# The attention convolution in two column tiles, one group of work earlier, and a product of the turn one group later

## The chip, the cores and the metric

The kernel runs on one core of a Trainium2 chip. The time is the device time of one execution in microseconds (us); a single profiled execution gives the trace. Its engines are named PE (TensorE, matrix products; PEld is its weight load), DVE (VectorE), ACT (ScalarE), POOL (GpSimd) and SP (SyncE, which issues the DMAs here). Each engine runs its own instruction stream in order, and the streams meet at semaphores.

## The reference

`x` has 32 images of 64 channels of 28x28. Two blocks follow one another, each behind a group normalisation over pairs of channels, and each result is added to its input.

```
x = x + L0(gn(x))      # sign(x) tiled 4 times, 3x3 grouped conv with sign(w1), bn, relu,
                       # 3x3 grouped conv with sign(w2), bn, weighted sum of 4 branches, relu(. + gn(x))
x = x + L1(gn(x))      # m = masks resized to 28x28; mid = gn(x) * m
                       # atten = sigmoid(conv7x7([mean_c(mid), max_c(mid), m]))
                       # out = mid * atten; instance norm; relu(5 * (gamma * out + beta))
```

The change touches only L1: the mean and the maximum over the channels, the 7x7 convolution over these three planes, and the sigmoid behind it.

## The kernel before

**Tiling.** Two images fill the 128 partitions (2 x 64 channels), 784 pixels in the free dimension. There are 16 such pairs, `t` = 0 to 15. The loops of all engines run over a step `k` = 0 to 15, as a software pipeline written out by hand: in step `k` the first block works on pair `k` (and prepares `k + 1`), the second block on older pairs. There is no planner; the order in each engine's program is the order of the text, and every dependence is a semaphore.

**TensorE in a step** (from line 1155): `conv2(k, 0)` (second 3x3 convolution, first half of the rows, L1006, 36 products in four 64x64 tiles), `conv1(k + 1, 0)` (first convolution for the next pair, L985, 18 products in two row tiles), `turn(k - 2, 0)`, `conv2(k, 1)`, the group means `group_1` (L945) and `group_2` (L953), `conv1(k + 1, 1)`, `attention(k - 3)`, `mix(k, 0)` and `mix(k, 1)` (L1025, 24 products in two column tiles), `turn(k - 2, 1)`, `turn(k - 2, 2)` and `join(k + 2)` (L967).

**The turn** (L1046) multiplies the masked image `o` by an identity with two extra columns, which puts the pixels on the partitions, so that VectorE can reduce over the channels: the maximum in `reduce_chunks` (L755), and the mean, which the extra columns give, as a copy (L757). An image pair has 7 chunks of 4 rows; `turn(t, 0)` and `turn(t, 1)` do three each, `turn(t, 2)` one. Parts 0 and 2 go to the bank `small[1]`, part 1 to `small[0]`. Results land in `red`, which has two buffers, one for each group of two pairs.

**The attention convolution** (L1060) runs once for two pairs, when `t` is odd, so in the even steps `k` from 4 on. It is 9 products in float32, each issued as two instructions: the weights are `red`, 112 partitions by 28 columns, the moving operand is `band`, 112 by 112. It accumulates 28x112 in columns 392 to 503 of `small[1]`, the same bank as the turn's part 0. The sigmoid (L576, ScalarE) writes `att_s`; `store_attention` (SyncE) puts it into memory and `load_attention` reads it back, spread over the channels, for `attend` (L430, GpSimd). The last two pairs get it through TensorE instead (`spread_attention`, L1079).

**VectorE in a step** (from line 883): statistics of `o` for pair `k - 6`, `split_sums(k, 0)` (L725), `stats_x1(k - 1)` (L646, behind `add_x(k - 1)` on GpSimd, L435), `reduce_chunks(k - 2, 0)`, `gates(k + 1, 0)` (L699, L702, L705), `split_sums(k, 1)`, `terms1`/`terms2`, `gates(k + 1, 1)`, statistics of later input pairs, `finish_block(k)` (L733), `reduce_chunks(k - 2, 1)` and `(k - 2, 2)`. The second `gates` writes what `conv2(k + 1, 0)` of the next step reads.

**ScalarE in a step** (from line 613): `round_sums2(k, 0)` (L550), `move_back(k, 0)` (L557), `round_sums1(k + 1, 0)` (L531, L542), `last_relu(k - 7)` (L586), `round_sums2(k, 1)`, `move_back(k, 1)`, `round_sums1(k + 1, 1)`, `sigmoid(k - 3)`, `sign_x(k + 2)` (L510), `normalise2(k - 1)` (L569), `pack_signs(k + 2)` (L525), `relu_block(k)` (L563).

**GpSimd** (from line 474) goes through `add_x`, `attend`, `scale3`, `last_sum`, `power2`, `mask_column` and `make_u` (L415), which multiplies by the mask and lets the turn start. **SyncE** (from line 322) issues in step `k` the loads of the mask, `store_attention(k - 3)`, in even steps `load_attention` for two pairs, and `store_out(k - 7)`, each behind its wait.

**Behind the loop** TensorE does `attention(13)`, the turn of pair 14, `keep_clock(8)` (products on a zero tile, L1068), `group_2(15)`, more of `keep_clock`, the turn of pair 15, `attention(15)` and `spread_attention`.

## Time and profile before

| what | us |
|---|---|
| median of 3 runs | 260.57 (258.95 to 261.13) |
| profiled execution | 262.13 |
| its span in the trace | 260.3 |
| PE busy, matrix products | 226.2 (87%) |
| DVE busy | 224.4 (86%) |
| ACT busy | 187.2 (72%) |
| POOL busy | 169.4 (65%) |

The profiled execution took 1.56 us more than the median; 1.83 us of it lie outside the span. The trace gives every instruction's start and duration from the start of the span. Busy shares are means over stages that differ: the start with its loads (to about 45 us), the loop in its steady form (steps 3 to 14, 57.3 to 210.3 us), and the end, in which GpSimd and ScalarE finish the last pairs. In the steps an even one is longer than an odd one, for the attention convolution is in the even ones.

### The profile page before, as it was taken

What the parts mean: (1) busy time and instruction counts of PE and PEld (TensorE: products, weight loads), DVE (VectorE), ACT (ScalarE), POOL (GpSimd) and SP (SyncE); (2) the same over time, 40 slices, a digit from 0 to 9 for tenths busy, and PEclk for the clock granted to TensorE, in tenths of its full rate; (3) what the DMA queues carried; (4) which work ended last, traced back from release to release, by engine and by line L of the source; (5) the groups of instructions that cost most, each with busy time, mean ns of one, the idle gap of its engine ahead of it and who ended that gap; (6) DMA issues with size and microseconds to landing.
All of it is one profiled execution on the core that took longest, in us unless ns stands there. A gap on an engine that the chain in (4) does not pass through costs nothing.

```text
span 260.3 us, 7041 instructions
## 1 busy us (share of the span) xinstructions
PE 226.2 (87%) x2693; PEld 145.3 (56%) x2693; DVE 224.4 (86%) x535; ACT 187.2 (72%) x228; POOL 169.4 (65%) x242
## 2 busy tenths in 40 slices
PE   8789887979999999998999999999999998577640
PEld 3356544555666566655665666557565666335630
DVE  4899899899999999999999999999899997565181
ACT  3966777878878987797979897989798863351311
POOL 4458121553526557498958797979697868889842
PEclk9999999999999999999999999999999999779555
DMA  6999604202010602241225122521342044141114
GB/s 201 373 289 400 236 13 125 70 0 64 3 63 16 176 0 64 83 107 65 64 73 178 62 64 74 180 75 56 105 146 95 31 140 152 58 154 62 62 62 185
DMA packets 11975, 28.81 MB, mean 111 GB/s; under 512 B 2230, under 2 KB 3383, under 8 KB 11943
## 3 DMA queue, kind: packets, MB, share of 16 engines
q1 hardware_dynamic: 11797, 28.37, 33.4%
q8 instruction: 21, 0.34, 0.5%
q14 instruction: 11, 0.09, 0.1%
q10 hardware_dynamic: 146, 0.01, 0.0%
HBM read 21.76 MB, written 6.61 MB: 109 GB/s over the span
## 4 chain that ended last, share of the span: by engine, by line
DVE 41%; PE 22%; issue 11%; POOL 10%; DMA 7%; ACT 6%; SPq 1%; POOLq 0%; DVEq 0%
DVE bnst L646 9%; DVE big L702 7%; PE big L1006 6%; PE big L985 6%; DVE RD L725 5%; POOL X L435 4%; DVE acc L733 3%; DVE S L705 3%; PE small L1046 3%; PE big L1079 3%; DVE gate L699 3%; DMA o<-in_w 2%; PE small L1060 2%; POOL o L415 2%; DVE red L755 2%
## 5 line engine op out<-in xcount | busy, mean ns | idle before, releaser
L1006 PE MATMUL big<-S,w2t 64*64 64x392 f16 x1152 | 55.3, 332 | 5.0 <-DVE S L705 4.9
L985 PE MATMUL big<-E,w1t 64*128 64x392 f16 x576 | 54.5, 331 | 1.3 <-DVE w1t L800 1.1
L1006 PEld LDWEIGHTS big<-S,w2t 64*64 64x64 f16 x1152 | 30.7, 106 | 24.7 <-DVE S L705 9.0
L985 PEld LDWEIGHTS big<-E,w1t 64*128 64x128 f16 x576 | 25.5, 94 | 23.6 <-issue 5.4
L1025 PE MATMUL big<-RD,wa 128*64 128x392 f16 x384 | 35.0, 330 | 3.2 <-issue 3.2
L1046 PE MATMUL small<-cs,o 128*112 128x130 f32 x224 | 33.6, 291 | 4.7 <-POOL o L415 2.2
L415 POOL TENSOR_TENSOR o<-o,mask_b 128x784 f32<-128x784 f32 x15 | 27.8, 1853 | 13.0 <-ACT o L569 10.3
L435 POOL TENSOR_TENSOR X<-X,acc 128x784 f32<-128x784 f32 x15 | 27.7, 1849 | 11.6 <-ACT acc L563 11.6
L1046 PEld LDWEIGHTS small<-cs,o 128*112 128x112 f32 x224 | 26.8, 179 | 15.0 <-issue 8.1
L646 DVE BATCH_NORM_STATS2 bnst<-X 128x6 f32<-128x392 f32 x64 | 32.9, 555 | 1.9 <-POOL X L435 1.1
L705 DVE SCALAR_TENSOR_TENSOR S<-big,thr,gate 128x784 f16<-128x784 f32 (+1 forms) x32 | 32.3, 1011 | 1.1
L586 ACT ACTIVATE o<-o,bi,sc 128x784 f32<-128x784 f32 x16 | 16.5, 1032 | 23.3 <-POOL sc L450 23.3
L407 POOL TENSOR_TENSOR r<-ve,mhalf 128x1 f32<-128x1 f32 x16 | 10.4, 648 | 35.0 <-DVE ve L675 34.6
L550 ACT ACTIVATE round<-big 128x784 f16<-128x784 f32 x32 | 26.1, 815 | 9.6 <-PE big L1006 9.6
L725 DVE SCALAR_TENSOR_TENSOR RD<-round,big 128x784 f16<-128x784 f16 x32 | 30.4, 950 | 1.8 <-ACT round L550 1.8
L1025 PEld LDWEIGHTS big<-RD,wa 128*64 128x64 bf16 x384 | 22.7, 109 | 13.9 <-issue 6.6
L702 DVE SCALAR_TENSOR_TENSOR big<-first,big 128x784 f32<-128x784 f16 (+1 forms) x32 | 30.2, 944 | 0.0
L531 ACT ACTIVATE round<-big 128x784 f32<-128x784 f32 x32 | 26.3, 821 | 4.9 <-PE big L985 4.8
L557 ACT ACTIVATE RD<-round 128x784 f16<-128x784 f16 x32 | 27.4, 857 | 1.0
L430 POOL TENSOR_TENSOR o<-o,att_b 128x784 f32<-128x784 f32 x14 | 26.6, 1903 | 0.8 <-DMA att_b<-attention_rows 0.8
L542 ACT ACTIVATE first<-round 128x784 f16<-128x784 f32 x30 | 25.7, 857 | 1.0
L455 POOL TENSOR_TENSOR o<-o,X 128x784 f32<-128x784 f32 x13 | 24.0, 1846 | 0.0
(130 smaller groups left out, 354.7 us busy)
## 6 DMA issues: line engine op xcount, KB each, us to landing
X<-in_x SPq DMA_DIRECT2D x16, 392.0 KB, 11.8
mask_b<-mask_rows SPq DMA_DIRECT2D x32, 196.0 KB, 4.0
out<-o SPq DMA_DIRECT2D x16, 392.0 KB, 2.4
att_b<-attention_rows SPq DMA_DIRECT2D x28, 196.0 KB, 3.7
o<-in_w SPq DMA_DIRECT2D x3, 576.0 KB, 7.2
o<-in_masks SPq DMA_DIRECT2D x1, 512.0 KB, 10.2
band<-in_band SPq DMA_DIRECT2D x1, 441.0 KB, 9.7
cs<-in_cst SPq DMA_DIRECT2D x1, 399.0 KB, 9.3
```

The source lines that it names most:

```text
L415: pool.tensor_tensor(o[:, t, :], o[:, t, :], mask_b[:, t % 2, :], ALU.mult).then_inc(u_ready, 1)
L430: pool.tensor_tensor(o[:, t, :], o[:, t, :], att_b[:, t % 2, :], ALU.mult).then_inc(o_ready, 1)
L435: pool.tensor_tensor(X[:, t, :], X[:, t, :], acc0[:, t % 2, :], ALU.add).then_inc(x1_ready, 1)
L557: act.activation(RD[:, t % 2, hh, 0, :], round2[:, hh, :], ACT.Copy, bias=-BASE).then_inc(whole2, 1)
L646: dve.bn_stats(bnst[:, n, t, i, :], src[:, HALF * i:HALF * (i + 1)]).then_inc(stats[n], 1)
L702: dve.scalar_tensor_tensor(ps, first[:, q, at:HW], -IMG, ps, ALU.mult, ALU.add).then_inc(parted1, 1)
L705: dve.scalar_tensor_tensor(inside(S2[:, t % 2, q, :], row, H - row), ps.rearrange("p (h w) -> p h w", w=W), thr[:, q:q + 1], gate0[:, q, a ...
L725: dve.scalar_tensor_tensor(RD[:, t % 2, hh, 1, :], round2[:, hh, :], BASE, sums(f"c2_{hh}"), ALU.subtract, ALU.subtract).then_inc(split, 1)
L985: mm = pe.matmul(acc[:, LOW + HALF * hh:LOW + HALF * (hh + 1)], w1t[64 * hh:64 * hh + 64, q, s, :], window(RH * hh, s // 3, s % 3, E[64 * ...
L1006: mm = pe.matmul(acc[64 * q:64 * q + 64, LOW + HALF * r:LOW + HALF * (r + 1)], w2t[64 * r:64 * r + 64, s, 64 * q:64 * q + 64], window(RH * ...
L1025: mm = pe.matmul(big[SLOT["y"]][64 * i:64 * i + 64, at:at + HALF], wa[:, i, r, n, :], RD[:, t % 2, hh, i, HALF * r:HALF * (r + 1)], start= ...
L1046: mm = pe.matmul(small[1 - n % 2][0:CP, at:at + P + 2], o[:, t, CP * j:CP * (j + 1)], cs[:, K_ID:K_ID + P + 2], start=True, stop=True)
```

## The change

- The attention convolution is cut into two column tiles. Each of the 9 products becomes two of half the columns (56 of 112), with the same weights `red`; their results go to partitions 0 to 27 and 32 to 59 of the same 56 columns of `small[1]`. The semaphore comes behind the last.
- The sigmoid becomes two activations of 28x56, one for each tile, and comes earlier in ScalarE's step: behind `round_sums1(k + 1, 0)`, ahead of `last_relu`.
- TensorE does `attention(k - 3)` where `turn(k - 2, 0)` was, and `turn(k - 2, 0)` behind `conv1(k + 1, 1)`, ahead of `mix`.
- VectorE does `reduce_chunks(k - 2, 0)` behind `terms2(k - 1)` instead of ahead of `gates(k + 1, 0)`.
- The waits follow: `attention(t)` waits for the three reductions of its own pair only; the turn's part 0 waits for the last sigmoid, since it writes that bank next, and its part 2 no longer does.

```diff
--- before.py
+++ after.py
@@ -63,6 +63,9 @@
 
 AT_GROUP = 496
 AT_ATT = 392
+
+AT_SIDES = 2
+AT_COLS = CP // AT_SIDES
 
 
 def wait(eng, sem, count):
@@ -203,6 +206,9 @@
 
         def group2_at():
             return small[0][:, AT_GROUP:AT_GROUP + 2]
+
+        def att_at(g):
+            return small[1][32 * g:32 * g + 4 * NJ, AT_ATT:AT_ATT + AT_COLS]
 
         x_in = [sem(f"x_in{t}") for t in range(NT)]
         w1_in = [sem(f"w1_in{q}") for q in range(2)]
@@ -573,7 +579,9 @@
                 if has(t) and t % 2:
                     act.wait_ge(att_done, t // 2 + 1)
                     wait(act, att_stored, t // 2 * 16)
-                    act.activation(att_s[:, :], small[1][0:4 * NJ, AT_ATT:AT_ATT + CP], ACT.Sigmoid).then_inc(sigm, 1)
+                    for g in range(AT_SIDES):
+                        s = act.activation(att_s[:, g * AT_COLS:(g + 1) * AT_COLS], att_at(g), ACT.Sigmoid)
+                    s.then_inc(sigm, 1)
 
             def repeat_picks():
                 act.wait_ge(cst_rest, 16)
@@ -615,12 +623,12 @@
                 move_back(k, 0)
                 if has(k + 1):
                     round_sums1(k + 1, 0)
+                sigmoid(k - 3)
                 last_relu(k - 7)
                 round_sums2(k, 1)
                 move_back(k, 1)
                 if has(k + 1):
                     round_sums1(k + 1, 1)
-                sigmoid(k - 3)
                 sign_x(k + 2)
                 normalise2(k - 1)
                 pack_signs(k + 2)
@@ -888,7 +896,6 @@
                 stats_x1(k - 1)
                 if k == 1:
                     keep_mask_rows()
-                reduce_chunks(k - 2, 0)
                 if has(k + 1):
                     gates(k + 1, 0)
                 if k == 0:
@@ -900,6 +907,7 @@
                 if k in BATCH_STEP:
                     terms1(BATCH_STEP[k])
                 terms2(k - 1)
+                reduce_chunks(k - 2, 0)
                 if has(k + 1):
                     gates(k + 1, 1)
                 for t in X_MID.get(k, ()):
@@ -1034,13 +1042,11 @@
                     pe.wait_ge(u_ready, t + 1)
                     wait(pe, var1, 3)
                     wait(pe, pooled, t * 3)
-                    if t == NT - 2:
-                        pe.wait_ge(sigm, t // 2)
+                    wait(pe, sigm, t // 2)
                 elif n == 1:
                     wait(pe, var2, t + 1 if t == 14 else min(t + 2, NT))
                 else:
                     pe.wait_ge(pooled, t * 3 + 1)
-                    wait(pe, sigm, t // 2)
                 for j in range(3 * n, min(3 * n + 3, NJ)):
                     at = (j - 3 * n) * (P + 2)
                     mm = pe.matmul(small[1 - n % 2][0:CP, at:at + P + 2], o[:, t, CP * j:CP * (j + 1)],
@@ -1050,17 +1056,19 @@
             def attention(t):
                 if not has(t) or t % 2 == 0:
                     return
-                pe.wait_ge(pooled, t * 3 + (4 if t < NT - 3 else 3))
+                pe.wait_ge(pooled, t * 3 + 3)
                 pe.wait_ge(var1, 3)
                 pe.wait_ge(mask_col, t + 1)
                 if t == 1:
                     pe.wait_ge(band_in, 16)
                 for m in range(9):
                     c, dj = m // 3, m % 3
-                    mm = pe.matmul(small[1][0:4 * NJ, AT_ATT:AT_ATT + CP],
-                                   red[:, t // 2 % 2, c, dj:dj + NJ, :].rearrange("p j b -> p (j b)"),
-                                   band[:, m * CH:(m + 1) * CH, :].rearrange("p k w -> p (k w)"),
-                                   start=(m == 0), stop=(m == 8))
+                    for g in range(AT_SIDES):
+                        k0 = m * CH + g * CH // AT_SIDES
+                        mm = pe.matmul(att_at(g),
+                                       red[:, t // 2 % 2, c, dj:dj + NJ, :].rearrange("p j b -> p (j b)"),
+                                       band[:, k0:k0 + CH // AT_SIDES, :].rearrange("p k w -> p (k w)"),
+                                       start=(m == 0), stop=(m == 8))
                 mm.then_inc(att_done, 1)
 
             def keep_clock(n, bank):
@@ -1161,7 +1169,7 @@
                     group_1(2)
                 if k == 1:
                     turn_mask()
-                turn(k - 2, 0)
+                attention(k - 3)
                 conv2(k, 1)
                 if k == 1:
                     pe.wait_ge(mask_rows, 2)
@@ -1172,7 +1180,7 @@
                     conv1(k + 1, 1)
                 if k == 0:
                     resize_mask_w()
-                attention(k - 3)
+                turn(k - 2, 0)
                 for hh in range(2):
                     mix(k, hh)
                 turn(k - 2, 1)
```

## Rows read from the trace of the kernel before

**Rows 1.** The page, part 2: granted TensorE clock in 40 slices of 6.5 us, in tenths.

```profile
PEclk9999999999999999999999999999999999779555
```

**Rows 2.** Windows, steps 8, 12, 13, 14: length; PE, PEld, DVE, ACT, POOL busy; PE clock.

```profile
122.20:134.80 12.60, 12.36 (x156) 7.95 (x148) 12.39 (x30) 10.44 (x13) 10.60 (x13) 1.00 0.12 34
...
172.40:185.50 13.10, 13.08 (x168) 8.54 (x168) 12.76 (x27) 10.85 (x14) 11.04 (x13) 1.00 0.12 34
...
185.50:197.50 12.00, 11.40 (x151) 7.13 (x150) 10.72 (x25) 11.44 (x14) 9.09 (x13) 1.00 0.50 169
...
197.50:210.30 12.80, 12.76 (x166) 8.40 (x166) 12.45 (x26) 9.96 (x13) 10.56 (x13) 1.00 0.11 35
```

**Rows 3.** Timeline, VectorE, steps 3 and 11: start, duration, line; in brackets idle before, releaser.

```profile
66.87 0.42 DVE L699 TENSOR_SCALAR gate<-first,thr 128x784 f16<-128x784 f16 x1 [0.37 <-ACT first L542]
...
164.30 1.04 DVE L646 BATCH_NORM_STATS2 bnst<-X 128x6 f32<-128x392 f32 x2 [0.31 <-POOL X L435]
```

**Rows 4.** Timeline of step 8, TensorE, ScalarE and VectorE.

```profile
124.69 0.92 PE L1046 MATMUL small<-cs,o 128*112 128x130 f32 x6
...
125.54 1.72 PE L1006 MATMUL big<-S,w2t 64*64 64x392 f16 x36
...
127.82 1.70 PE L985 MATMUL big<-E,w1t 64*128 64x392 f16 x18
...
129.46 1.91 PE L1060 MATMUL small<-band,red 112*28 112x112 f32 x18
...
130.42 0.86 ACT L542 ACTIVATE first<-round 128x784 f16<-128x784 f32 x1
...
131.29 2.18 PE L1025 MATMUL big<-RD,wa 128*64 128x392 f16 x24
...
131.48 0.42 DVE L699 TENSOR_SCALAR gate<-first,thr 128x784 f16<-128x784 f16 x1
```

**Rows 5.** Timeline of step 8, VectorE: the reduction that moves, and what follows it.

```profile
127.37 0.51 DVE L755 TENSOR_REDUCE red<-small 112x6 f32<-112x384 f32 x1
...
127.87 0.41 DVE L699 TENSOR_SCALAR gate<-first,thr 128x784 f16<-128x784 f16 x1
```

**Rows 6.** Groups of instructions by shape: matrix products in four, two and one tile.

```profile
L1006 PE MATMUL big<-S,w2t 64*64 64x392 f16 x1152 | 55.3, 332 | 5.0 <-DVE S L705 4.9
...
L1025 PE MATMUL big<-RD,wa 128*64 128x392 f16 x384 | 35.0, 330 | 3.2 <-issue 3.2
...
L1060 PE MATMUL small<-band,red 112*28 112x112 f32 x144 | 15.3, 260 | 0.9 <-DVE red L757 0.9
```

**Rows 7.** Timeline, step 12 and start of 13: ScalarE, VectorE, TensorE.

```profile
181.12 0.86 ACT L542 ACTIVATE first<-round 128x784 f16<-128x784 f32 x1
...
182.01 0.42 DVE L699 TENSOR_SCALAR gate<-first,thr 128x784 f16<-128x784 f16 x1
...
185.51 1.72 PE L1006 MATMUL big<-S,w2t 64*64 64x392 f16 x36
```

**Rows 8.** Timeline, step 15, GpSimd.

```profile
211.52 1.85 POOL L435 TENSOR_TENSOR X<-X,acc 128x784 f32<-128x784 f32 x1 [0.54 <-ACT acc L563]
...
214.18 1.85 POOL L430 TENSOR_TENSOR o<-o,att_b 128x784 f32<-128x784 f32 x1 [0.81 <-DMA att_b<-attention_rows]
```

**Rows 9.** Timeline behind the loop: ScalarE, TensorE and GpSimd.

```profile
223.37 0.24 ACT L576 ACTIVATE att_s<-small 28x112 f32<-28x112 f32 x1
...
223.75 1.92 PE L1046 MATMUL small<-cs,o 128*112 128x130 f32 x12 [2.21 <-POOL o L415]
...
230.57 0.57 POOL L407 TENSOR_TENSOR r<-ve,mhalf 128x1 f32<-128x1 f32 x1 [0.63 <-DVE ve L675]
...
241.57 1.04 ACT L586 ACTIVATE o<-o,bi,sc 128x784 f32<-128x784 f32 x1 [4.55 <-POOL sc L450]
...
242.52 0.24 ACT L576 ACTIVATE att_s<-small 28x112 f32<-28x112 f32 x1
```

**Rows 10.** Windows of one microsecond behind the loop.

```profile
225.00:226.00 1.00, 0.68 (x4) 0.35 (x2) 0.96 (x4) 0.00 (x0) 1.00 (x1) 0.50 0.05 13
```


## Prediction, made before the change was run

> **What bounds the kernel now.** I read the page first, for the stages. The granted TensorE clock is at its full level, 2.4 GHz, up to the last seven slices and falls there, to 1.2 GHz in the end [rows 1]. So in the loop a product costs what its row says, and only behind the loop does the clock have to be watched.
>
> Next the windows, one for each step of the loop. In step 8 DVE is busy 12.39 of 12.60 us and PE 12.36: two engines that are both full. In step 14, which like 12 has no input statistics left for DVE, PE is busy 12.76 of 12.80 and DVE 12.45. In step 13, an odd one without the attention convolution, DVE is busy 10.72 of 12.00 and PE 11.40 [rows 2]. The timeline tells how the two hold each other: in step 8 ScalarE ends `first` at 130.42 + 0.86 = 131.28, and DVE takes up its gates at 131.48 [rows 4]. DVE is bound by its own order there, with 0.20 us of slack toward PE. In step 12 `first` ends at 181.98 and the gates start at 182.01: no slack [rows 7]. Up to about step 11 DVE sets the pace, and each delay of it stays. Gain can come only from what it waits for: 0.37 us in step 3 for `first`, 0.31 us in step 11 for the sum on POOL [rows 3]. From step 12 on, PE and DVE take turns.
>
> Behind the loop the chain of waits goes over POOL: the attention rows land late, so that `attend(10)` starts at 214.18 after 0.81 us of waiting [rows 8], and from there POOL's queue runs almost closed to the last scale that the last but three `last_relu` needs (241.57, after 4.55 us of waiting); the sigmoid for the last two pairs stands behind it at 242.52 [rows 9].
>
> **The change, part by part.**
>
> *The convolution's length.* Now 18 instructions take 1.91 us [rows 4]; one is 0.26 long [rows 6], so they follow one another every (1.91 - 0.26) / 17 = 0.097 us. After, there are 36 with half the columns. No row shows such a pair in float32. The nearest rows are the tiled products: in two column tiles 24 of 0.33 us take 2.18 [rows 4, 6], one every 0.080, in four tiles 36 take 1.72, one every 0.040. Both are the columns' time divided by the tiles. By that law half the columns in two tiles give 0.024 us and a length of 0.26 + 35 x 0.024 = 1.1 us. The shortest interval that any row shows is 0.040, which gives 1.66. Without any concurrency it is 0.0485 and 1.96, and if an instruction costs what it costs now, 0.097 and 3.66. I take 0.032, between the law and the shortest interval shown, as the rows of tiles are nearest: 1.4 us.
>
> The Trainium skill has a rule against this (TensorEngine Tiling (Array Packing), "Instruction Overhead"): a matmul has a fixed overhead of about 60 cycles, so one must not take the tiling factor from a dimension that is already small. Halving 112 columns goes toward that; by a strict reading the time would be that of the slower rival below. No row here shows products of 56 columns at full clock.
>
> *The order on PE.* In the even steps 4 to 14 the convolution takes the place of the turn's part 0, which holds 125.54 - 124.69 = 0.85 us [rows 4]. So `conv2(k, 1)` starts 1.38 - 0.85 = 0.53 later. What this costs is read behind it. `conv2(8, 1)` ends near 127.2, `conv1(9, 1)` starts at 127.82 [rows 4], and the group mean between takes half of that gap; the other 0.3 is a wait for DVE's statistics. With the 0.20 before the gates, slack is 0.5: step 8, and step 6, which repeats the pattern, lose nothing. Steps 4 and 10, with terms of a batch on DVE, have 0.8. Step 12 has 0.03 [rows 7], so DVE's gates come 0.50 later; but step 13 holds 1.28 us of idle DVE [rows 2], which takes this up. PE itself goes from the second `conv1` to `conv2(13, 0)` with 0.85 instead of 1.86 before `mix`, so the 185.51 [rows 7] doesn't move out. Step 14 has no odd step with room behind it before the end: +0.50.
>
> In the odd steps the turn leaves the place before `conv2(k, 1)` and the second `conv1` is done 0.85 earlier. DVE-bound steps keep none of it but the 0.37 of step 3 [rows 3]. The turn's part 0 then stands ahead of `mix`; where PE waited for S before the next step, it fills that wait.
>
> *The order on DVE.* The reduction takes 127.87 - 127.37 = 0.50 us [rows 5] and is done once either way. The gates that it stood ahead of are reached 0.50 earlier; in the odd steps `first` is ready about 0.45 before them, so some 0.05 of new waiting in each of steps 3, 5, 7, 9: +0.2. `terms2` comes 0.50 earlier, and with it `power2` and the queue on POOL behind it: the 0.31 in step 11 goes. In its new place the reduction waits for the turn behind `conv1(k + 1, 1)`; in step 8 that turn would end near 130.8 and DVE arrives at about 131. That is the tightest cover of the change: should the turn be late, `gates(k + 1, 1)`, the next `conv2` and the whole step are queued behind it.
>
> *ScalarE.* A second activation of 0.24 [rows 9], hidden in the loop (10.60 busy of 12.60 or less in the steps shown but 13 [rows 2]). The sigmoid now stands ahead of `last_relu` and `round_sums2(k, 1)`, but the convolution ends before ScalarE gets there: 124.69 + 1.38 = 126.1, against a `first` that was still being written then. The first sigmoid's table load moves with it, and meets slack in step 4.
>
> *DMAs.* `store_attention(11)` and the loads behind it in SP's queue leave some 4.5 us earlier, as the mask loads and stores behind them do, so the 0.81 of `attend(10)` [rows 8] goes. What is late next is `add_x(14)`, which ends at 211.52 + 1.85 = 213.37. In step 15 the turn's part 0 falls behind `group_2(14)`, which delays `mix` by 0.85 us; ScalarE takes up `relu_block(15)` only after `normalise2(14)`, which covers it.
>
> *Behind the loop.* The sigmoid of pair 13 ends at 223.61 and the turn of pair 14 starts at 223.75 [rows 9]: the second activation delays it, and over `group_2(15)` also `power2(15)`, which waits already (0.63 us [rows 9]). +0.25. The last sigmoid is bare: +0.25. The shorter convolution for pair 15 is worth nothing, as its sigmoid waits for POOL.
>
> *Sum.* Up to step 12: -0.37 - 0.31 + 0.2 = about -0.45. Step 14: +0.50, so the block of pair 14 ends at +0.05. `attend(10)` starts at about 213.5 instead of 214.18: -0.7. Tail +0.5. Together -0.2 us. The profiled execution (262.13, span 260.3) would become 261.9; it stood 1.56 above the median, and the median of 260.57 becomes 260.4.
>
> **The rivals.** About 1% (2.6 us) is what a measurement of this kernel can tell from no change.
>
> *The tiles do not run together (0.0485 each, 1.96 us).* Then 1.11 is added in each even step: 0.3 in steps 4 and 10, 0.6 in 6 and 8, 1.08 in 14, in sum +2.9 - 0.45 = +2.4 at pair 14's block. Less 0.7, plus 0.5: +2.2, 262.8. Against it speaks that the column tiles of `mix` overlap fully [rows 6]. Chance 0.12.
>
> *Slower: short instructions are bound by issue or weight loads.* In the even steps the convolution then stands between ScalarE's `first` and DVE's gates. The price grows with the length; it crosses +2.6 at about 2.05 us, an interval of 0.051. At 0.097 it adds 2.81 per even step: 2.0 in steps 4 and 10, 2.3 in 6 and 8, 1.5 in 12 (after the idle of 13), 2.8 in 14: 12.9 - 0.45 - 0.7 + 0.5 = +12.2, 272.8. For it: twice the instructions, each with a weight load and little to hide it. Against: 36 products with their loads already pass at 0.040 [rows 4]. Chance 0.14, most of it near the crossing.
>
> *Faster: both engines lose their waits.* If step 12 to 14 shed DVE's idle beyond some 0.3 a step (windows of 12, 13, 14: 37.90 - 35.93 = 1.97, so 1.07 [rows 2]) instead of gaining a stall, pair 14's block ends at -1.5; `attend(10)` gives 0.7 more; and if PE, kept busy later by the moved turn, does not fall to the half clock that it has at 225 [rows 10], `group_2(15)` comes in time and 0.63 goes, the two sigmoids hidden. -2.9: 257.7. Chance 0.17.
>
> **How the numbers follow.** Forecast 0.57: between intervals of 0.024 (step 14 +0.22, in all -0.5) and 0.040 (steps 6 and 8 +0.3 each, 14 +0.78: +0.7), so 260.1 to 261.3, and with the runs' own spread of about 1 us 259.2 to 262.2. The range to hold 8 in 10 takes in the tiles that don't overlap and the near part of the faster case: 257.8 to 262.8. Faster by over 1% 0.17, within 1% 0.57 + 0.12 = 0.69, slower 0.14.
>
> **What would show it.** The convolution's 36 instructions in 1.1 to 1.7 us; no DVE wait for `first` in step 3; waits of DVE for `first` of 0.2 to 0.8 in steps 12 and 14; `attend(10)` right behind `add_x(14)`; 0.5 us of sigmoid. Wrong would be: a DVE wait for the moved turn in many steps, a convolution over 2 us, steps 4 to 10 shorter by more than 0.2 us each (then PE, not DVE, had set the pace), or another clock behind the loop.

## The result, and the profile after

The change made the kernel slower. The median of 20 runs is 262.13 us against 260.88 for 20 runs of the kernel before; the ratio is 1.0067, with a 95% interval from 1.0043 to 1.0092, so about 1.75 us were lost (1.1 to 2.4). This ratio leaves out the executions of a slower state; over all executions the medians differ by 1.25 us. The forecast was a gain of 0.2 us.

The two profiled executions do not show this in their totals: 261.93 us after (span 260.1) against 262.13 before (span 260.3). The one of before stood 1.25 us above the median of its runs, the one of after 0.2 below. So the traces are compared stage by stage, and behind the loop with care, since the clock falls at other moments from one execution to the next.

The page of the kernel after, parts 1 and 2 (busy time, share, instructions; granted clock in 40 slices, which answers to [rows 1]):

```profile
PE 219.5 (84%) x2837; PEld 137.8 (53%) x2837; DVE 227.3 (87%) x535; ACT 187.8 (72%) x236; POOL 171.3 (66%) x242
...
PEclk9999999999999999999999999999999997997555
```

PE is relieved of 6.7 us (226.2 before), yet DVE is busy 2.9 us longer (224.4 before) with the same operations. The windows of steps 8, 12, 13 and 14 (columns as in [rows 2]) show the same shift:

```profile
121.90:134.50 12.60, 12.40 (x186) 7.81 (x186) 12.39 (x30) 10.61 (x14) 10.46 (x13) 1.00 0.36 109
172.00:185.00 13.00, 12.24 (x188) 7.71 (x187) 12.64 (x27) 11.94 (x16) 10.05 (x12) 1.00 0.32 98
185.00:197.30 12.30, 12.15 (x157) 7.26 (x155) 11.98 (x26) 10.90 (x14) 10.05 (x12) 1.00 0.33 114
197.30:209.60 12.30, 11.53 (x182) 7.36 (x182) 11.98 (x26) 10.37 (x15) 10.07 (x12) 1.00 0.34 93
```

In step 14 PE is now free for 0.77 us, and DVE, busy 11.98 of 12.30, is the fuller engine. Over steps 12 to 14 DVE's busy time is 36.60 us against 35.93 [rows 2], with no operation added; single steps can't be compared so, since the windows follow PE and DVE's work crosses their borders.

TensorE in step 8, in order of time (answers to [rows 4]):

```profile
125.30 1.08 PE L1068 MATMUL small<-band,red 112*28 112x56 f32 x36
126.31 1.72 PE L1014 MATMUL big<-S,w2t 64*64 64x392 f16 x36
```

The convolution is as short as the prediction's law of the tiles says (the columns' time divided by the tiles, 1.1 us): its 36 instructions take 1.08 us.

The clearest measure is the length of each step on DVE, from the start of `finish_block` in one step to its start in the next. The kernels that tell most are in this table (us); "loop" is the sum from step 3 to step 14.

| kernel | 3 | 4 | 5 | 6 | 7 | 8 | 9 | 10 | 11 | 12 | 13 | 14 | loop |
|---|---|---|---|---|---|---|---|---|---|---|---|---|---|
| before | 12.04 | 14.29 | 11.56 | 13.71 | 12.53 | 13.70 | 11.88 | 13.12 | 12.32 | 12.03 | 13.09 | 12.04 | 152.31 |
| after | 11.74 | 14.29 | 11.99 | 13.69 | 13.28 | 13.71 | 12.32 | 13.16 | 12.29 | 12.32 | 12.31 | 12.34 | 153.44 |
| `tiles_alone` | 12.03 | 14.30 | 11.56 | 13.71 | 12.54 | 13.71 | 12.03 | 13.12 | 12.25 | 12.04 | 12.26 | 12.03 | 151.58 |
| `order_alone_2` | 11.74 | 14.44 | 11.98 | 14.22 | 13.27 | 14.21 | 12.33 | 13.24 | 12.29 | 13.02 | 12.32 | 13.03 | 156.09 |
| `before_gate_early` | 12.03 | 14.29 | 12.00 | 13.70 | 13.03 | 13.69 | 12.59 | 13.10 | 13.17 | 12.57 | 13.20 | 12.59 | 155.96 |
| `after_half_attend` | 11.74 | 14.30 | 11.69 | 13.70 | 12.65 | 13.69 | 11.70 | 13.11 | 11.74 | 12.20 | 11.80 | 12.20 | 150.52 |

A second trace of the kernel before (`before_again`, 260.60 us, span 258.8) has the same steps to 0.02 us and a loop of 152.32: inside the loop a difference of 0.1 us is real. Outside it is not so: the two traces of this one kernel differ by 0.37 us ahead of the loop and by 1.17 behind it, and where the first has a granted clock of 0.50, from 225 to 231 us, the second has 1.00. So the loop lost 1.13 us: 1.62 in steps 5, 7 and 9, 0.59 in 12 and 14, less 0.30 in step 3 and 0.78 in step 13.

What got longer is one operation, the gate: `gate<-first,thr`, the first line of `gates(k + 1, 0)`. Timeline of the kernel after, step 9, VectorE:

```profile
139.54 1.04 DVE L654 BATCH_NORM_STATS2 bnst<-X 128x6 f32<-128x392 f32 x2
...
140.82 0.73 DVE L707 TENSOR_SCALAR gate<-first,thr 128x784 f16<-128x784 f16 x1
141.47 0.97 DVE L710 SCALAR_TENSOR_TENSOR big<-first,big 128x784 f32<-128x784 f16 x1
```

and GpSimd at the same time:

```profile
139.47 1.85 POOL L436 TENSOR_TENSOR o<-o,att_b 128x784 f32<-128x784 f32 x1
```

The same two operations in the kernel before:

```profile
140.12 0.51 DVE L755 TENSOR_REDUCE red<-small 112x6 f32<-112x384 f32 x1
...
140.62 0.41 DVE L699 TENSOR_SCALAR gate<-first,thr 128x784 f16<-128x784 f16 x1
```

```profile
138.85 1.85 POOL L430 TENSOR_TENSOR o<-o,att_b 128x784 f32<-128x784 f32 x1
```

Before, `reduce_chunks(k - 2, 0)` stood ahead of the gate and covered `attend`'s last half microsecond: the gate started 0.08 us before `attend` ended (140.70) and took 0.41. After, the gate is reached inside `attend` (to 141.32) and takes 0.73. The seven steps that have an `attend` of this kind (5, 7, 9, 11 to 14) all show it: 0.67 to 0.73 instead of 0.41, 2.03 us more in sum. Below, "held" means this: an operation's record is longer than usual because it ends only with GpSimd's. The groups by shape say the same in one line each, first after and then before:

```profile
L707 DVE TENSOR_SCALAR gate<-first,thr 128x784 f16<-128x784 f16 x30 | 14.2, 473 | 0.9 <-ACT first L548 0.7
```

```profile
L699 DVE TENSOR_SCALAR gate<-first,thr 128x784 f16<-128x784 f16 x30 | 12.5, 417 | 1.3 <-ACT first L542 1.2
```

The idle column does not betray such a cost, since the engine counts as busy. In step 7 a second small loss stands beside it: the moved reduction starts after 0.21 us of idle time, for no releaser that the trace shows.

```profile
119.04 0.56 DVE L763 TENSOR_REDUCE red<-small 112x6 f32<-112x384 f32 x1 [0.21 <-issue]
```

The Trainium skill (SBUF — State Buffer, "Who interferes with whom") has a reason for the hold: VectorE and GpSimd share one pair of SBUF ports, a `tensor_scalar` that enters a two-port mode takes it, and the second to come is blocked until the first is done; an operation with at most one SBUF input and outside these modes does not contend. The rows agree, but for the end: a blocked gate would take its 0.41 us from the release at 141.32, and this one ends at 141.55, as if part of it had been under way. They agree on the exception: the statistics of `X` at 139.54, which read one tensor, run beside the same `attend` in their usual 1.04 us. The ports themselves no run shows.

Behind the loop, GpSimd and ScalarE (answers to [rows 8, 9]):

```profile
214.21 1.83 POOL L436 TENSOR_TENSOR o<-o,att_b 128x784 f32<-128x784 f32 x1
```

```profile
241.06 1.04 ACT L594 ACTIVATE o<-o,bi,sc 128x784 f32<-128x784 f32 x1 [4.55 <-POOL sc L456]
242.12 0.42 ACT L583 ACTIVATE att_s<-small 28x56 f32<-28x56 f32 x2
```

`attend(10)` has no wait any more (0.81 before), but starts no earlier (214.21 for 214.18), as the longer loop has eaten the gain. The last sigmoid is 0.18 us longer.

### The profile page after: what moved, and what is told of

Read it like the earlier page. It is cut to its first block, busy times and chain, and to the rows that moved or that the text cites. A ratio compares the mean times of both kernels' runs of the same rounds, so it can differ in the third digit from the quotient of the medians.

```text
span 260.1 us, 7336 instructions
## 1 busy us (share of the span) xinstructions
PE 219.5 (84%) x2837; PEld 137.8 (53%) x2837; DVE 227.3 (87%) x535; ACT 187.8 (72%) x236; POOL 171.3 (66%) x242
## 4 chain that ended last, share of the span: by engine, by line
DVE 41%; PE 19%; issue 15%; POOL 10%; ACT 7%; DMA 5%; SPq 1%; POOLq 0%; DVEq 0%
DVE bnst L654 9%; DVE big L710 8%; DVE RD L733 7%; PE big L1014 5%; PE big L993 4%; POOL X L441 4%; POOL o L421 4%; PE big L1087 3%; PE small L1052 3%; DVE red L763 3%; DMA o<-in_w 2%; DVE S L713 2%; PE big L1033 2%; DVE gate L707 2%; DVE acc L741 2%
## 5 line engine op out<-in xcount | busy, mean ns | idle before, releaser
L1033 PE MATMUL big<-RD,wa 128*64 128x392 f16 x384 | 36.4, 341 | 0.3 <-issue 0.3
L1052 PEld LDWEIGHTS small<-cs,o 128*112 128x112 f32 x224 | 27.5, 183 | 15.1 <-issue 8.7
L413 POOL TENSOR_TENSOR r<-ve,mhalf 128x1 f32<-128x1 f32 x16 | 12.3, 766 | 31.4 <-DVE ve L683 30.7
L1033 PEld LDWEIGHTS big<-RD,wa 128*64 128x64 bf16 x384 | 21.3, 112 | 11.5 <-issue 0.7
L569 ACT ACTIVATE acc<-acc,b 128x784 f32<-128x784 f32 x16 | 15.2, 949 | 13.5 <-DVE acc L741 13.4
```

What stands on the lines that cost most here:

```text
L1033: mm = pe.matmul(big[SLOT["y"]][64 * i:64 * i + 64, at:at + HALF], wa[:, i, r, n, :], RD[:, t % 2, hh, i, HALF * r:HALF * (r + 1)], start= ...
L1052: mm = pe.matmul(small[1 - n % 2][0:CP, at:at + P + 2], o[:, t, CP * j:CP * (j + 1)], cs[:, K_ID:K_ID + P + 2], start=True, stop=True)
```

## The experiments

Each kernel was timed in alternation with the kernel before on the same chip, except where a single execution is stated. Beside the loop, two parts of the trace are used: from `attend(10)` to `attend(13)`, and from there to the end of the span.

**1. The tiles alone.** The kernel before with `att_at`, the two column tiles and the two activations, and the old order.

> The kernel before with the two column tiles and the two activations alone; every order as before. Port theory (VectorE's f16 gates operation is held by GpSimd's attend, because the moved reduction no longer stands ahead of it): gates stay at a mean of 0.42 us, and the convolution's 1.08 instead of 1.91 us shortens steps 12 and 14: ratio to before 0.994 to 0.999. Sigmoid theory (the second activation and its place cost the time): ratio 1.002 or more. End-of-loop theory (the turn behind group_2(14) lets the clock fall): no such fall here, ratio as in the port theory.

Measured: ratio 1.0057 (1.0018 to 1.0096). The loop is 0.73 us shorter, nearly all in step 13 (13.09 to 12.26), which follows the full PE of step 12 [rows 2]. It is lost behind the loop, where `attend(10)` waits 1.05 us for its rows and the end (from `attend(13)`) takes 22.94 instead of 22.63. So the tiles are not what made the loop longer, and they aren't a gain by themselves either.

**2. The order alone.** After with whole products and one activation:

```diff
-AT_SIDES = 2
+AT_SIDES = 1
```

> The changed kernel with the convolution and the sigmoid whole, all orders as changed. If the order is what costs the loop: 153.4 us or more, up to 154.5, since the whole convolution takes 0.83 us more of the even steps at its early place; ratio 1.005 to 1.012. If the second activation and the tiles cost it: under 152.6, ratio under 1.002.

Measured: 1.0121 (1.009 to 1.0151), from three executions. The profiled one took 1195.01 us and tells nothing of the steps, so the same kernel was profiled once more:

> order_alone again, for its trace. It was timed at 1.2% over before. If the whole convolution in its early place is on the path: loop 154.5 to 156, with VectorE waiting for first in the even steps 6, 8, 12 and 14. If not, 153.4 as with tiles.

263.81 us, a loop of 156.09. Odd steps equal those of after to 0.01 us; steps 6, 8, 12 and 14 are 0.5 to 0.7 longer, steps 4 and 10 only 0.15 and 0.08. Two costs are thus apart: the new order brings the odd steps' loss, and an even step with the long convolution between the two halves of `conv2` loses more, in the pattern that the first rival of the prediction had for long convolutions. The tiles take that second cost away entirely.

**3. Is it the gate's meeting with `attend`?** First, GpSimd does `scale3(k - 6)` ahead of `attend(k - 5)`:

```diff
-                attend(k - 5)
                 scale3(k - 6)
+                attend(k - 5)
```

> The changed kernel with scale3(k-6) ahead of attend(k-5) on GpSimd, so that small operations and not the 1.85 us product run when VectorE starts its first gates of a step. Port theory: the mean of the first gates operation falls from 0.473 to about 0.42 us over all 30, steps 5, 7, 9, 11 to 14 lose 0.3 us each, pair 14's block ends 1.5 to 2.5 us earlier, ratio to before 0.998 to 1.001. End-of-loop theory: the gates may get shorter but the ratio stays at 1.005 to 1.008, for the fall of the clock in step 15 is untouched.

Measured: 1.0147 (1.007 to 1.0224), loop 155.15. The expectation of 0.998 to 1.001 failed. The gate is freed in six of the seven steps (mean 421 ns), but GpSimd's two long operations are now back to back, and the small `ve` of the block statistics (L683, 128x1, 0.22 us when undisturbed) is held instead:

```profile
L683 DVE SCALAR_TENSOR_TENSOR ve<-dm,veps 128x1 f32<-128x1 f32 x18 | 10.3, 573 | 0.6
```

It was 373 ns on the mean after, and 306 and 371 in the two traces of before, where the loop has the same five holds (1.59 and 1.57 us in sum). Second, in the steps concerned the gate goes behind the subtraction that reads PSUM:

```diff
+                if not behind:
+                    gate()
                 ...
+                if behind:
+                    gate()
+                    dve.wait_ge(gated0, t * 2 + q + 1)
```

> The changed kernel; in steps 5, 7, 9 and 11 to 14 VectorE does the first gates operation behind, instead of ahead of, the subtraction in PSUM (1.0 us later, when GpSimd's attend is over), with one more wait. Loop, from the block of pair 2 to that of pair 14: 152.3 us before, 153.4 changed. Port theory: the operation falls from 0.68-0.73 to 0.42 us in these seven steps, loop about 151.8 (7 x 0.3 less, 7 x 0.07 more for the wait), ratio to before 0.998 to 1.002. Order theory (the moved turn and convolution hold the loop by themselves): the loop stays at 153 or more, ratio 1.005 to 1.008.

Measured: 1.005 (1.0022 to 1.0078), loop 153.17, 0.27 less than after. Step 5 falls from 11.99 to 11.70, the others stay: the gate's mean is 408 ns, `ve`'s 448. What the gates lose in holds, the five `ve` of the loop gain in part (2.95 us for 1.59).

Third, the work that holds is made shorter. `attend` multiplies only the first half of the columns, in the kernel after and in the kernel before; half of the attention product is left out in both.

> The changed kernel with half of attend left out (columns 0 to 391 of 784 for pairs 0 to 13), so that GpSimd is done before VectorE's first gates. Port theory: gates 0.37 to 0.42 us in all steps, loop 151.5 or less, that is below the 152.3 of before. Order theory: loop 153.0 to 153.4, as GpSimd's product has no part in it.

> The kernel before with the same half of attend left out. Port theory: its gates run behind attend already (0.41 us), so the loop stays within 0.3 of 152.3. If GpSimd's load in general holds the loop, it falls by 1 us or more here too.

One execution each: 256.98 and 258.44 us. The loop goes from 153.44 to 150.52 in after (-2.92) and from 152.31 to 151.84 in before (-0.47). Gate and GpSimd in step 9 of the former:

```profile
140.71 0.42 DVE L707 TENSOR_SCALAR gate<-first,thr 128x784 f16<-128x784 f16 x1
```

```profile
139.35 1.02 POOL L436 TENSOR_TENSOR o<-o,att_b 128x392 f32<-128x392 f32 x1
```

With the meeting gone, the changed kernel's loop is 1.32 us **shorter** than the other's; with it, 1.13 longer. So the meeting costs the changed kernel 2.45 us more than it costs the kernel before, and this is shown by taking it away in both. The gain falls where the gates were held: 0.30, 0.63, 0.62, 0.55, 0.12, 0.51 and 0.14 in steps 5, 7, 9 and 11 to 14, against 0.35 in step 7 and 0.14 in step 9 of before.

It can't be added up from the holds. In after the operations held between step 3 and the end of step 15 are seven gates (2.03 us), five `ve` (1.59) and, in step 7, an operation of 128x3 (L686, 0.56 for 0.22); in before five `ve` (1.57) and the same 128x3 (0.54 for 0.16); in the half forms none. Yet freeing the `ve` of steps 11 to 14 gave before nothing (TensorE is full in steps 12 and 14 [rows 2]), and in steps 12 and 14 of after two holds of 0.6 us in sum gave 0.12 and 0.14. The half forms also show what the new order costs by itself: 0.47 us in step 7, with the same idle 0.21 ahead of the reduction though its turn had ended 1.65 earlier, and 0.12 to 0.15 in steps 5, 12 and 14. The cause of the 0.21 is open.

Fourth, the meeting is made in the kernel before, by one move and nothing else of the change:

```diff
-                reduce_chunks(k - 2, 0)
                 if has(k + 1):
                     gates(k + 1, 0)
+                reduce_chunks(k - 2, 0)
```

> The kernel before with one edit: on VectorE reduce_chunks(k-2, 0) behind instead of ahead of gates(k+1, 0). TensorE, ScalarE and GpSimd as before. Port theory: the first gates operation starts 0.5 us earlier, inside attend, and takes 0.68 to 0.73 us in steps 5, 7, 9 and 11 to 14; loop 152.3 + 0.5 to 2.0, ratio 1.003 to 1.009. Order theory: gates 0.42, loop 152.3 or less, ratio 0.998 to 1.001.

Measured: 1.0149 (1.0095 to 1.0203), the loop 3.65 us longer, in steps 5, 7, 9 and 11 to 14 and nowhere else. VectorE and GpSimd in step 9:

```profile
142.69 0.58 DVE L699 TENSOR_SCALAR gate<-first,thr 128x784 f16<-128x784 f16 x1
```

```profile
141.19 1.86 POOL L430 TENSOR_TENSOR o<-o,att_b 128x784 f32<-128x784 f32 x1
```

All seven gates are held, for 0.16 to 0.32 us each, 1.52 us in sum against the usual 0.41; no `ve` of the loop is. There is a second cost, which I had not foreseen: in the kernel before the attention convolution waits for that reduction as well, since both use one bank, and the convolution is now the one that is late. Waits of TensorE in this kernel:

```profile
PE small L1060 <- DVE red L757: 5.1, 7, 0.9
```

That was 0.9 us in the kernel before [rows 6]. So the move alone makes the holds of the gates, but it doesn't price them; the half forms do.

**4. Moving GpSimd's sum.** `last_sum(k - 7)` goes from behind `scale3` to just before `make_u(k - 1)`, to free `ve`.

> The changed kernel with GpSimd's last_sum moved from behind scale3 to just ahead of make_u, where GpSimd waits for the normalisation. In swap_gates the gates got 0.3 us shorter and the loop did not (153.17): VectorE's ve (L683) grew from 0.37 to 0.45, for it is held until last_sum ends. Port theory, in its wider form (every VectorE operation with all operands in SBUF waits for GpSimd's big product, so GpSimd's queue clamps VectorE at ve): ve 0.22 in the loop, gates still 0.7, loop about 151.5, ratio to before 0.992 to 0.999. If only the gates mattered: loop 153.4 as changed.

> The kernel before with the same move of last_sum. Wider port theory: its ve was held too (0.31 mean, 0.54 in steps 12 and 14), so the loop falls from 152.3 to about 151.5, and behind the loop about 1 us more goes, as last_sum(8) fills the wait of 1.01 us for the normalisation; ratio 0.990 to 0.998. Otherwise: unchanged, 0.998 to 1.002.

> The changed kernel with last_sum ahead of make_u, the first gates operation behind the subtraction in steps 5, 7, 9, 11 to 14, and the last two convolutions and sigmoids (pairs 13 and 15) whole. Port theory: neither ve nor gates are held, loop 150.0 to 150.8, like the 150.5 with half of attend left out; end of loop 0.3 us shorter for the whole sigmoid; ratio to before 0.986 to 0.993. Order theory: 1.000 or more.

> The kernel before with the two tiles for pairs up to 11, the last two convolutions whole, last_sum ahead of make_u, all other orders as before. Port theory: loop 150.6 to 151.2 (tiles_alone had 151.6), then attend(10) waits for the attention rows by 1 us or more, since the sigmoid is late in its old place; ratio to before 0.990 to 0.996, that is no better than all_four.

Measured: 1.0124 (1.0081 to 1.0166), 1.011 (1.0063 to 1.0157), 1.0294 (1.022 to 1.0368, with `swap_gates` and `last_whole` in it) and 1.0031 (0.9978 to 1.0084, the kernel before with tiles for the pairs below 13). `ve` is free in all (219 ns). Three lose, against forecasts of a gain; the fourth can't be told from before, but its loop is 153.44 against 151.58 for `tiles_alone`. In the two made from before, VectorE's statistics wait for GpSimd instead. Waits of VectorE in `before_sum_later`:

```profile
DVE bnst L646 <- POOL X L435: 4.8, 4, 2.1
```

In the two made from after, the later gate of the step meets GpSimd as well. In `all_four`, step 14, VectorE and GpSimd:

```profile
209.89 3.98 DVE L717 TENSOR_SCALAR gate<-first,thr 128x784 f16<-128x784 f16 x1 [0.27 <-ACT first L554]
209.99 1.86 POOL L467 TENSOR_TENSOR o<-o,X 128x784 f32<-128x784 f32 x1
211.80 1.85 POOL L427 TENSOR_TENSOR o<-o,mask_b 128x784 f32<-128x784 f32 x1
```

This one gate of 0.41 us was held through two products of GpSimd, and the step took 15.74 us instead of 12.34; in step 12 another took 2.17, and in step 11 of `after_sum_later` one took 1.95. The moved sum runs right ahead of `make_u`, and so makes the longest holds of all.

**5. Behind the loop.** In step 15 `turn(13, 0)` stands behind `group_2(14)`. TensorE in after:

```profile
215.61 0.38 PE L961 MATMUL small<-mv,cs 128*128 128x2 f32 x2 [1.90 <-DVE mv L656]
...
216.68 3.71 PE L1033 MATMUL big<-RD,wa 128*64 128x392 f16 x24
```

PE waited 1.90 us, the granted clock fell to 0.50 at 218, and the mix took 3.71 instead of 2.25; `finish_block(15)` comes 10.12 us after that of 14, against 8.32. `last_turn` does that turn between the halves of `conv2(15)`, as before:

```diff
+                if k == NT - 1:
+                    turn(k - 2, 0)
                 conv2(k, 1)
```

> The changed kernel with the turn's part 0 of step 15 back ahead of conv2(15, 1). End-of-loop theory: no clock at 0.5 in step 15, mix(15) in 2.2 instead of 3.7 us, pair 15's block 2.5 us earlier, ratio to before 0.999 to 1.002. Port theory: finish of pair 15 moves too, but GpSimd's queue sets the end, and the ratio stays at 1.005 to 1.008.

Measured: 1.0098 (1.006 to 1.0136), no gain. The wait is cut into 0.37 and 0.52, the clock stays at 1.00 and the step is 7.94, but the end does not move: `attend(10)` to `attend(13)` takes 23.47 against 22.99. GpSimd's queue hides step 15 in either form. A fall of the clock that looks bad in a window was worth nothing here.

The two convolutions behind the loop (pairs 13 and 15) may be another matter. `last_whole` does these two whole in the kernel after; `only_last_tiled` is the kernel before with these two tiled. The former's edit:

```diff
+def sides(t):
+    return 1 if t >= 13 else 2
```

> The changed kernel with the convolutions and sigmoids of pairs 13 and 15 whole. From the start of attend(13) to the end of the span before had 22.6 us, changed 22.9. If the second activation is the 0.3: 22.6 here, loop 153.4, ratio to before 1.004 to 1.007. If the tiles' shorter work behind the loop mattered through the clock: attend(10) to attend(13) moves by 0.5 us.

> The kernel before with only the convolutions and sigmoids of pairs 13 and 15, behind the loop, in two tiles and two activations. Loop 152.3 as before. Clock theory (0.8 us less work for TensorE ahead of the last spread makes the clock fall sooner and more often): end part 22.9 us, ratio to before 1.003 to 1.008. If only the second activation counts: 0.3 to 0.6 us, ratio 1.000 to 1.002.

Measured: 1.0006 (0.9972 to 1.0039) and 1.0099 (1.0059 to 1.0139). With tiles on these two alone the kernel before is slower by about 1%, its loop 152.31 as it was; with these two whole, the kernel after can't be told from before, though its loop is still 153.44. The spread over the channels in `only_last_tiled`,

```profile
244.09 7.13 PE L1096 MATMUL big<-att_s,picks 28*128 28x112 f32 x32 [3.58 <-issue]
```

and in `last_whole`:

```profile
244.01 3.83 PE L1094 MATMUL big<-att_s,picks 28*128 28x112 f32 x32 [1.45 <-issue]
```

The same 32 products, at the level of 1.2 GHz and, but for 0.2 us, at that of 2.4. Which of the two comes is a matter of chance in each execution: in both traces of before it was 7.13 or 7.14 too. But the chance seems to differ. In the seven traces with tiles behind the loop (the half forms aside) the spread takes 7.06 to 7.13 us in six and 6.30 in one; in the ten with whole products there it takes 3.83 to 7.14, and over 7 only in the two of before. The end from `attend(13)` follows it: 22.94 us with tiles and 22.63 whole where both spreads take 7.13, and 19.83 in `last_whole`. So the tiles there with their activations cost 0.31 us at equal clock, and up to 2.8 more go with the spread's clock.

The mean granted clock over all executions of a kernel points the same way: 0.959 for before (about a hundred), 0.9586 for `last_whole`, 0.960 for `before_gate_early`, and 0.9517 for after, 0.9517 for `only_last_tiled`, 0.948 for `tiles_alone`. The other kernels of this document fit, 0.947 to 0.954 with tiles there and 0.958 to 0.966 without, except `all_four`, whole and yet 0.948; its trace has a source of its own, for TensorE waited 3.75 us behind the held gate and the clock was at 0.50 for 5.8 us of step 15. Over before's executions the time falls as the clock rises (median 262.25 us at 0.950 to 0.955, 260.87 at 0.956 to 0.962, 260.12 above). Two things keep this from being a price. The mean takes in stretches that have nothing to do with the tiles: the trace of `only_last_tiled` has 3.4 us at 0.50 ahead of the loop, and 2.3 of the 2.8 us by which its span exceeds that of `before_again` lie there, where the two kernels are the same. And the forecast for `only_last_tiled` by this theory was 1.003 to 1.008, below the 1.0099 measured, whose interval begins at 1.0059. That the kernel with tiles there is slower is measured; that the lower clock is the cause, and for how much of it, is not shown.

**6. A better kernel.** Before, with tiles for all convolutions but the last two (pairs 13 and 15, behind the loop), the old order, and `scale3(9)` ahead of `attend(10)` in step 15 alone, where the attention rows are late:

```diff
+                if k == NT - 1:
+                    scale3(k - 6)
                 attend(k - 5)
-                scale3(k - 6)
+                if k < NT - 1:
+                    scale3(k - 6)
```

> The kernel before with tiles for pairs up to 11, the last two whole, and in step 15 scale3(9) ahead of attend(10) on GpSimd, so that the wait for the attention rows is filled. Loop 151.6 (tiles_alone), attend(10) no later for its rows, end as before: 1 us under before, ratio 0.995 to 0.999, and 1% under the changed kernel.

> tiles_best again, on another chip perhaps: ratio to before 0.987 to 0.995; loop 151.6, or 152.6 where the attention rows come late for attend in step 7, so that the gates fall inside it.

Measured: 0.9894 (0.9858 to 0.993), and in the second series 0.9949 (0.9907 to 0.9991). It is faster than before in both series, and so than after, which is slower than before. `scale3(9)` fills the wait, and the tiles keep the 0.8 us of step 13. The traces account for about 1 us: 0.8 in the loop of the second, and 0.2 between the end of the loop and `attend(13)` against `before_again`. The rest of the 2.8 us of the first series goes with a mean clock of 0.966, and its cause is open. Even here the hold shows: in step 7 of the first, `attend(2)` waited 0.72 us for a DMA, and the gate fell into it (in steps 9 and 13 too, 0.91 and 0.59).

```profile
113.67 1.06 DVE L717 TENSOR_SCALAR gate<-first,thr 128x784 f16<-128x784 f16 x1
```

```profile
112.66 1.85 POOL L442 TENSOR_TENSOR o<-o,att_b 128x784 f32<-128x784 f32 x1 [0.72 <-DMA att_b<-attention_rows]
```

That loop is 152.60; in the second trace, without that late DMA, it is 151.50.

## Why the prediction was wrong

**The step that failed** is "The order on DVE". It says that the gates "are reached 0.50 earlier" and costs this at 0.05 us of waiting for `first` in each of four steps, +0.2. It looked for who must deliver to the gate, and not for who works beside it. The wait for `first` did not come in any step of the loop; instead the gate was held by GpSimd's `attend` for 2.03 us in seven steps. Steps 5, 7 and 9 lost 1.62 against the 0.15 expected, and the loop came out at +1.13 instead of +0.05. The half forms show that the meeting is the cause: without it the same order gives a loop 1.32 shorter. Of the 1.62, 0.55 are there without the meeting too, 0.47 of them in step 7, for which the prediction had no term.

The sign was wrong, although 262.13 lies in the range of 257.8 to 262.8. That is luck: the upper end stood there for tiles that don't overlap, and they overlap fully.

**The length of the convolution** was mis-sized in the safe direction: 1.08 us, the low end of the range, for 1.4 forecast. The rule of the Trainium skill on short dimensions (TensorEngine Tiling (Array Packing), "Instruction Overhead") did not bite: the instructions follow one another every 0.0247 us, as the law has it. Nor does the rule hold the price of 0.097 each that the prediction's strict reading took from it; the page's figure of about 60 cycles gives, as an estimate at 2.4 GHz, 0.025. Neither rival that rested on the length came true.

**Steps 3 and 11.** Both waits went, as predicted. Step 3 gave 0.30 for 0.37. Step 11 gave 0.03 for 0.31, for its gate is held by 0.27.

**Steps 12 to 14.** Forecast was +0.50 in 12, taken up in 13, and +0.50 in 14. Measured +0.29, -0.78, +0.30. None of the waits for `first` of 0.2 to 0.8 in steps 12 and 14 is there. The holds of the gates in 12 and 14 are 0.27 and 0.29; in the half form of after both steps are still 0.16 longer than before. And `tiles_alone` shows -0.83 in step 13: where PE was busy 13.08 of 13.10 us [rows 2] the shorter convolution is a plain gain. That the prediction read as slack taken up; it was wrong in both, with errors that partly cancel.

**`attend(10)`.** The wait did go, and the start stayed (214.21 for 214.18), for what is late next is all of the loop in front of it. The forecast of -0.7 took the end of the loop as fixed.

**Behind the loop.** The two activations were costed at 0.25 each; the last is 0.18 and bare; for that of pair 13 the turn waits, but the stretch from `attend(10)` to `attend(13)` is no longer (22.99 for 23.01). "The shorter convolution for pair 15 is worth nothing" is likely a second failed step: `only_last_tiled` is slower, with a mean granted clock of 0.9517 for 0.959, but the run does not part the convolutions from their activations.

**The covers.** The turn behind `conv1(k + 1, 1)`, called the tightest of the change, was done before VectorE had room for its reduction in every step but 7, where the idle 0.21 stands ahead of it; in the half form that turn had ended long before. The slower rival (an issue-bound convolution) was the wrong mechanism; none of the rivals named the two engines' meeting. The "faster" rival, both engines losing their waits, is near what the half form of `attend` shows: a loop 1.32 us shorter than its own before, for the 1.5 of the rival.

**A reading.** The prediction has the clock fall in the last seven slices; [rows 1] has it in the last six. Nothing rests on it.

In sum, against the trace of `before_again`, whose 260.60 us are near the median of before: +0.12 ahead of the loop, +1.12 in it, -0.21 from it to `attend(10)`, -0.02 from there to `attend(13)`, and +0.32 to the end, in which both spreads ran at 1.2 GHz. That is the 1.33 by which the spans and the times differ, close to the 1.25 between the medians of all executions. The 0.4 more in the 1.75 is not in these traces; that the spread runs at the lower clock more often in after is a candidate, not shown.

## What to carry to other kernels

Before an operation is moved on VectorE, look at what GpSimd does at its new time: a short operation with all operands in SBUF may be held until GpSimd's ends, and it shows only as a longer busy time, so compare the mean duration of one shape before and after. A reduction from PSUM can be the cover that keeps two such operations apart, and is then worth its place. Moving GpSimd's work instead can make the holds longer, where two of its long operations then stand back to back. Near the end of a kernel, time the removal of TensorE's work by itself: here it made the kernel slower, and in the traces the products behind it ran at the lower clock more often.

## What the runs showed of the hardware

- A `tensor_scalar` of 128x784 in f16 that meets GpSimd's product ends 0.22 to 0.23 us behind it, whenever it starts: in all 56 cases of the traces in which it took over 0.45 us, with durations from 0.45 to 3.98. One that starts in the last 0.19 us of GpSimd's product takes its usual 0.41.
- The hold goes the other way too. In three steps of `scale_first` the gate starts with or just ahead of `attend` (102.78 for 102.82, 129.94 for 129.95, 156.39 for 156.41); there it takes 0.37 us, and `attend` 2.04 to 2.07 instead of 1.85. But the gate of 3.98 us in `all_four` starts 0.10 ahead of GpSimd's sum, and is the one that is held: the recorded starts alone don't tell which of the two gives way.
- An operation of 128x1 is held as well. In after one took 1.38 us for 0.22, and ended with GpSimd's sum (228.13 + 1.84 = 229.97); all 76 of the traces that took over 0.3 us end 0.01 to 0.02 behind GpSimd's. Timeline, VectorE and GpSimd:

```profile
228.13 1.84 POOL L461 TENSOR_TENSOR o<-o,X 128x784 f32<-128x784 f32 x1
...
228.61 1.38 DVE L683 SCALAR_TENSOR_TENSOR ve<-dm,veps 128x1 f32<-128x1 f32 x1
```

- Float32 products of 56 columns in two column tiles follow one another every (1.08 - 0.214) / 35 = 0.0247 us, a quarter of the 0.097 that whole ones of 112 columns take.
